# Expert rows of a routed feed-forward layer: the low parts of the second hidden block placed on idle partitions

## The chip, the core and the metric

The program runs on one core of a Trainium2 chip. Its engines work side by side and meet through semaphores: PE (TensorE, matrix products into PSUM; PEld are its weight loads), DVE (VectorE), ACT (ScalarE), POOL (GpSimd, which here also issues the gathers by index) and SP (SyncE, which issues most other transfers). The metric is the device time of one execution in microseconds (us). Before the change three runs took 677.15, 682.48 and 682.58 us.

## The reference, cut to what matters

Two layers act on 8 sequences of 256 rows of 256 channels: attention with a mixture-of-experts feed-forward layer, then linear attention with a ternary feed-forward layer. The change lies in the mixture of experts. Each row chooses 2 of 8 experts, and an expert computes

```
h1 = x @ W1[e]              # 256 -> 176
h3 = x @ W3[e]              # 256 -> 176
y  = (silu(h1) * h3) @ W2[e]   # 176 -> 256
```

The two results of a row are weighted by its gate values and added. The sum over the 176 inner channels of the last product is taken in two blocks, one of 128 channels and one of 48.

## The kernel before, in words

**Exact products from three.** Full-precision products are built from rounded operands. A value v is split into a high part hi, which ACT writes by a rounding copy (`take`), and a low part lo = v - hi, which DVE writes (`split`, line 963). A product then takes three matmuls: hi with the high weights, hi with the low weights, lo with the high weights (lines 1355 to 1357, and 1619 to 1621).

**Tiles and slots.** Rows are sorted by expert into 39 tiles of 128 rows. The function `tiles`, written once for each engine, walks through 44 slots; in slot s

- PE transposes the hidden values of tile s-3 (128x176, padded with zeros to 256 columns) and the gathered input of tile s into one PSUM bank of 512 columns: inputs in columns 0 to 255, the two hidden blocks in 256 to 383 and 384 to 511. In the second block only the first 48 partitions hold channels, the other 80 hold zeros;
- PE multiplies tile s-1 by W1 and W3 (six matmuls of 352 columns, "up"), and tile s-4 by W2 (six matmuls of 256 columns, three for each block, "down");
- ACT writes the high part of the bank (`mh_hi`), a tanh of tile s-1 (`mth`) and the result of tile s-4 (`yt`); DVE writes the low part (`mh_lo`, line 963) and the hidden values of tile s-1 (`mu`, `mhd`, lines 1193 and 1195).

The products of slot s+1 wait for the low part of slot s (`m_lo`). Slots 0 to 13 are interleaved by the string DRAIN with the last attention tiles and the shared expert (`phase_a`); slots 14 to 43 belong to `phase_m`, which from slot 17 on mixes one step of `prep` into each: DVE works out row numbers there, then quantizes the weights of the last layer (`w12q` and `w3q`, lines 1248 and 1249), one pair of instructions in each of nine slots. Around these slots, POOL scatters row numbers and gathers the input tiles (`xt`), SP loads lists of row numbers (`tb_x`) and stores results (`y_rows`); an engine works through its own queue in order.

**Weights.** `pack_weights` puts the rows of W2 into two blocks of 128 partitions; the second block holds 48 rows and zeros. The high and low parts of all weights are made on the chip, before the tiles.

Of the kernel before, what the change touches and what calls it, by code (L numbers as in the profile page):

```python
# [8 lines left out]
F32 = mybir.dt.float32  # L9
# [4 lines left out]
ALU = mybir.AluOpType  # L14
# [3 lines left out]
P = 128  # L18
D = 256
# [40 lines left out]
O_E2 = KD * SHID  # L60
# [38 lines left out]
def build(nc, x, w_a, w_e, w_b, tern12, tern3, rbias, brows, rope0, rope1, eye, tri, etab, out):  # L99
    ctx = ExitStack()  # L100
    with ctx:
        def sb(name, cols, dt=F32, where=ctx):
            return where.enter_context(nc.sbuf_tensor(name, [P, cols], dt))

        def sem(name):
            return ctx.enter_context(nc.semaphore(name))
# [51 lines left out]
        with ExitStack() as inner:  # L158
            we_hi, we_raw = sb("we_hi", W_E, F32R, inner), sb("we_raw", W_E, F32, inner)
        with ExitStack() as inner:  # L160
            sb("we_hi_", W_E, F32, inner)
            we_lo = sb("we_lo", W_E, F32R, inner)
# [47 lines left out]
        with ExitStack() as inner:  # L210
# [12 lines left out]
            mh_hi = [sb(f"mh_hi{i}", 512, F32R, inner) for i in range(2)]  # L223
            mh_lo = [sb(f"mh_lo{i}", 512, F32R, inner) for i in range(2)]
# [17 lines left out]
        bS = [bank_s[:, i * 512:(i + 1) * 512] for i in range(2)]  # L242
# [36 lines left out]
        m_ps, m_hi, m_lo, m_up, m_th, m_hid, m_dn, m_y = (sem(f"m_{n}") for n in ("ps", "hi", "lo", "up", "th", "hid", "dn", "y"))  # L279
# [667 lines left out]
        def _(dve):  # L947
            ops = nc.vector
            steps = itertools.count(1)

            def link(ins):
                ins.then_inc(dve_step, 1)
                dve.wait_ge(dve_step, next(steps))
# [7 lines left out]
            def split(src, hi, dst, s_hi, n_hi, s_lo):  # L961
                dve.wait_ge(s_hi, n_hi)
                ops.tensor_tensor(dst, src, hi.bitcast(F32), ALU.subtract).then_inc(s_lo, 1)  # L963
# [219 lines left out]
            def tiles():  # L1183
                ops.memset(mhd_all[:, :].rearrange("p (i n) -> p i n", i=4)[:, :, INTER:2 * P], 0.0)
                for s in range(M_SLOTS):
                    a, z = (0 if s < NTILE else D), (512 if 0 <= s - HT_LAG < NTILE else D)
                    if a < z:
                        split(bS[s % 2][:, a:z], mh_hi[s % 2][:, a:z], mh_lo[s % 2][:, a:z], m_hi, s + 1, m_lo)
                    i = s - 1
                    if 0 <= i < NTILE:  # L1190
                        dve.wait_ge(m_th, i + 1)
                        ps = bP[i % 2]
                        link(ops.scalar_tensor_tensor(out=mu[i % 2][:, :], in0=mth[i % 2][:, :], scalar=1.0, in1=ps[:, 0:INTER],
                                                           op0=ALU.add, op1=ALU.mult))
                        ops.scalar_tensor_tensor(out=mhd[i % 4][:, 0:INTER], in0=mu[i % 2][:, :], scalar=0.5, in1=ps[:, INTER:SHID],
                                                 op0=ALU.mult, op1=ALU.mult).then_inc(m_hid, 1)
                    yield

            def prep():
# [44 lines left out]
                for j in range(3):  # L1244
                    for i in range(3):
# [5 lines left out]
                        yield  # L1251

            slots = tiles()
            phase_a(front, project, first, attend, tail, output, shared, table, ready, slots)
            phase_m(slots, prep)
# [93 lines left out]
        def _(pe):  # L1349
            def tr(dst, src):  # L1350
                return nc.tensor.transpose(dst, src, ident[:, :])  # L1351

            def exact(ps, hi, lo, w_hi, w_lo, kn, first=True):
                for k in range(kn):
                    nc.tensor.matmul(ps, hi(k), w_hi(k), start=first and k == 0, stop=False)  # L1355
                    nc.tensor.matmul(ps, hi(k), w_lo(k), start=False, stop=False)  # L1356
                    ins = nc.tensor.matmul(ps, lo(k), w_hi(k), start=False, stop=k == kn - 1)  # L1357
                return ins
# [219 lines left out]
            def tiles():  # L1578
                offs = {}
                for s in range(M_SLOTS):  # L1580
                    if s in TABLE_FROM[0:3]:
                        pe.wait_ge(m_tab, TABLE_FROM.index(s) + 1)
                    if s < NTILE:
                        offs[s] = pe.value_load(tb_i[0:1, NTILE + s:NTILE + s + 1], min_val=0, max_val=(EXPERTS - 1) * EPW)
                    ht = s - HT_LAG
                    if s < NTILE or 0 <= ht < NTILE:
                        if s >= 2:
                            pe.wait_ge(m_lo, s - 1)
                        if 0 <= ht < NTILE:
                            pe.wait_ge(m_hid, ht + 1)  # L1590
                            tr(bS[s % 2][:, D:D + P], mhd[ht % 4][:, 0:P])
                            ins = tr(bS[s % 2][:, D + P:512], mhd[ht % 4][:, P:2 * P])
                        if s < NTILE:
                            pe.wait_ge(m_in[s % 4], 16 * (s // 4 + 1))
                            for k in range(KD):
                                ins = tr(bS[s % 2][:, k * P:(k + 1) * P], xt[s % 4][:, k * P:(k + 1) * P])
                        ins.then_inc(m_ps, 1)
                    i = s - 1
                    if 0 <= i < NTILE:
                        e1 = offs[i]  # L1600
                        pe.wait_ge(m_lo, s)
                        if i >= 2:
                            pe.wait_ge(m_hid, i - 1)
                        hi, lo = mh_hi[i % 2], mh_lo[i % 2]
                        exact(bP[i % 2][:, 0:SHID], lambda k: hi[:, k * P:(k + 1) * P], lambda k: lo[:, k * P:(k + 1) * P],
                              lambda k: we_hi[:, bass.ds(e1 + (O_E13 + k * SHID), SHID)],
                              lambda k: we_lo[:, bass.ds(e1 + (O_E13 + k * SHID), SHID)], KD).then_inc(m_up, 1)
                    i = s - DN_LAG
                    if 0 <= i < NTILE:
                        e2 = offs.pop(i)  # L1610
                        pe.wait_ge(m_lo, s)
                        if i >= 2:
                            pe.wait_ge(m_y, i - 1)
                        hi, lo = mh_hi[(s - 1) % 2], mh_lo[(s - 1) % 2]
                        y = bC[i % 2][:, 0:D]
                        for c in range(2):
                            h1, h0 = (m[:, D + c * P:D + (c + 1) * P] for m in (hi, lo))
                            wh, wl = (w[:, bass.ds(e2 + (O_E2 + c * D), D)] for w in (we_hi, we_lo))
                            nc.tensor.matmul(y, h1, wh, start=c == 0, stop=False)
                            nc.tensor.matmul(y, h1, wl, start=False, stop=False)  # L1620
                            ins = nc.tensor.matmul(y, h0, wh, start=False, stop=c == 1)
                        ins.then_inc(m_dn, 1)
                    yield

            def prep():
# [5 lines left out]
                yield  # L1631

            slots = tiles()
            phase_a(front, project, first, attend, tail, output, shared, table, ready, slots)
            phase_m(slots, prep)
# [112 lines left out]
def fold(w):  # L1748
    rows, cols = w.shape
    n = -(-rows // P)  # L1750
    full = np.zeros((n * P, cols), w.dtype)
    full[:rows] = w
    return full.reshape(n, P, cols).transpose(1, 0, 2).reshape(P, n * cols)


def channel_order():
    return np.concatenate([np.arange(0, D // 2, 2), np.arange(1, D // 2, 2), np.arange(D // 2, D)])


def pack_weights(i):  # L1760
    wq = i["L0_attn_W_Q"].T.reshape(D, DH, 4, 2, G).transpose(0, 2, 4, 3, 1).reshape(D, D)
    wk = i["L0_attn_W_K"].T.reshape(D, DH, KV).transpose(0, 2, 1).reshape(D, P)
    wv = i["L0_attn_W_V"].T.reshape(D, DH, KV).transpose(0, 2, 1).reshape(D, P)
    up = np.concatenate([i["L0_ffn_sw1"].T, i["L0_ffn_gate_w"].T, i["L0_ffn_sw3"].T], 1)
    w_a = np.concatenate([fold(np.concatenate([wq, wk, wv], 1)), fold(i["L0_attn_W_O"].T), fold(up), fold(i["L0_ffn_sw2"].T)], 1)
    w_e = np.concatenate([fold(w) for e in range(EXPERTS)
                          for w in (np.concatenate([i["L0_ffn_W1"][e], i["L0_ffn_W3"][e]], 1), i["L0_ffn_W2"][e])], 1)
    order = channel_order()
    win = i["L1_attn_W_in"].reshape(3, D, D)[:, order, :].reshape(3 * D, D).T
    w_b = np.concatenate([fold(win), fold(i["L1_attn_W_out"].T[order])], 1)  # L1770
    return tuple(np.ascontiguousarray(w) for w in (w_a, w_e, w_b))
# [68 lines left out]
```

## Time and profile before

| what | value |
|---|---|
| median of the three runs | 682.48 us (677.15 to 682.58) |
| the profiled execution's own time | 680.26 us |
| span of its trace | 678.4 us |
| mean granted TensorE clock | 0.916 of full speed |
| busy time: PE, PEld | 523.6 us (77%), 421.3 us (62%) |
| busy time: DVE, ACT, POOL | 421.7 us (62%), 278.2 us (41%), 281.2 us (41%) |
| slots of tiles in the trace | from about 345 to 469 us after the span's start |

The busy shares are means over stages with different limits. Durations below come from the profiled execution, whose own time is 2.2 us under the median of the runs. An idle time in brackets stands with the instruction or transfer that ended it. The ends of matmuls are modelled, so their starts are read, not their durations.

### The profile page before, as it was taken

How to read it: one execution, taken by the hardware profiler on the slowest of the kernel's cores; microseconds unless marked ns; L12 is line 12 of the kernel's file. 1: busy time of each engine (PE TensorE's matmuls, PEld its weight loads, DVE VectorE, ACT ScalarE, POOL GpSimd, SP SyncE). 2: the span in 40 equal slices, each digit the busy share in tenths (PEclk: the TensorE clock that was granted, in tenths of full speed). 3: DMA queues.
4: the chain of work that ended last, by engine and by line, in shares of the span. 5: the costliest groups of instructions: out<-in, count | busy, mean ns of one | idle time of the engine just before them, and what ended most of it. 6: DMA issues, size and time to landing. Idle time of an engine off the chain costs nothing.

```text
span 678.4 us, 10481 instructions
## 1 busy us (share of the span) xinstructions
PE 523.6 (77%) x3562; PEld 421.3 (62%) x3562; DVE 421.7 (62%) x1057; ACT 278.2 (41%) x587; POOL 281.2 (41%) x385
## 2 busy tenths in 40 slices
PE   3556878888888889787759797896277888988866
PEld 2433555656475656555449796785266778877765
DVE  4542647767575767575465656893457778777643
ACT  2416363645546373634414355653032334333222
POOL 3454251626464463601252636521675544523200
PEclk9566869999998999999889899999578999999988
DMA  8600000100101010101053345333411101100000
GB/s 294 261 16 17 1 17 16 48 17 9 56 1 48 1 48 1 34 16 32 17 189 92 58 131 168 109 94 134 135 43 31 34 14 49 47 15 17 1 16 31
DMA packets 31636, 40.09 MB, mean 59 GB/s; under 512 B 9664, under 2 KB 27584, under 8 KB 30688
## 3 DMA queue, kind: packets, MB, share of 16 engines
q1 hardware_dynamic: 26304, 25.83, 11.4%
q0 software_dynamic: 4432, 9.33, 5.7%
q10 hardware_dynamic: 848, 4.26, 1.7%
q8 instruction: 30, 0.49, 0.4%
q14 instruction: 22, 0.18, 0.2%
HBM read 27.25 MB, written 12.03 MB: 58 GB/s over the span
## 4 chain that ended last, share of the span: by engine, by line
PE 50%; DVE 19%; ACT 9%; DMA 7%; issue 4%; SPq 2%; POOL 2%; ACTq 1%; another core or an unknown queue 0%; DVEq 0%; POOLq 0%
PE bank_s L1351 4%; PE bank_c L1454 4%; PE bank_c L1435 3%; DVE nmx L1041 3%; PE bank_p L1351 3%; PE bank_s L1485 3%; PE bank_p L1355 3%; DMA tb_x<-row_ids 3%; ACT pT L813 2%; PE bank_g L1355 2%; PE bank_p L1357 2%; PE bank_p L1356 2%; PE bank_g L1357 2%; PE bank_g L1356 2%; DMA xt<-h_rows,tb_x 2%
## 5 line engine op out<-in xcount | busy, mean ns | idle before, releaser
L813 ACT ACTIVATE pT<-bank_s 128x512 f32<-128x512 f32 x128 | 69.4, 595 | 40.8 <-PE bank_s L1485 40.2
L1041 DVE TENSOR_REDUCE nmx<-bank_c 128x2 f32<-128x512 f32 x75 | 51.6, 688 | 34.9 <-PE bank_c L1454 32.7
L641 POOL DMA_INDIRECT xt<-h_rows,tb_x x39 | 37.5, 962 | 40.9 <-PE bank_s L1351 28.5
L538 POOL TENSOR_TENSOR rt<-raw,rope_sb 128x384 f32<-128x384 f32 x14 | 14.0, 1003 | 94.5 <-ACT raw L750 74.5
L1454 PE MATMUL bank_c<-kT,qT 64*128 64x256 f32 x150 | 39.0, 342 | 15.3 <-DVE nmx L1041 14.8
L1454 PEld LDWEIGHTS bank_c<-kT,qT 64*128 64x128 f32 x150 | 23.4, 195 | 37.5 <-DVE nmx L1041 30.3
L1485 PE MATMUL bank_s<-qT,kT 64*128 64x512 f32 x128 | 38.5, 528 | 8.5 <-ACT pT L813 4.6
L681 POOL DMA_INDIRECT yg<-y_rows,row x32 | 31.3, 979 | 26.9 <-DMA y_rows<-yt 18.3
L1355 PE MATMUL bank_p<-we_hi,mh_hi 128*128 x78 | 30.3, 389 | 14.4 <-DVE mh_lo L963 14.1
L1041 DVE TENSOR_REDUCE nmx<-bank_s 128x2 f32<-128x512 f32 x53 | 34.5, 684 | 9.4 <-PE bank_s L1454 5.7
L963 DVE TENSOR_TENSOR mh_lo<-bank_s,mh_hi 128x512 fp32r<-128x512 f32 (+1 forms) x42 | 27.2, 648 | 19.9 <-ACT mh_hi L738 19.8
L1435 PE MATMUL bank_c<-pT,vv 128*32 128x256 f32 x512 | 37.3, 412 | 0.0
L1739 PE MATMUL bank_c<-w3q,fT_hi 128*128 128x256 f32 x96 | 26.3, 308 | 13.3 <-DVE fT_lo L963 13.3
L627 POOL DMA_INDIRECT row_ids<-tok,pos x32 | 31.7, 990 | 9.7 <-issue 8.4
L579 POOL TENSOR_TENSOR we_lo<-we_raw,we_hi 128x1216 fp32r<-128x1216 f32 x8 | 22.2, 2781 | 19.4 <-ACT we_hi L782 19.4
L1739 PEld LDWEIGHTS bank_c<-w3q,fT_hi 128*128 128x128 f32 x96 | 20.1, 209 | 14.7 <-ACT qb L919 8.5
L738 ACT ACTIVATE mh_hi<-bank_s 128x512 fp32r<-128x512 f32 (+1 forms) x42 | 23.8, 566 | 10.6 <-PE bank_s L1351 9.9
L1485 PEld LDWEIGHTS bank_s<-qT,kT 64*128 64x128 f32 x128 | 15.8, 200 | 19.0 <-ACT pT L813 10.7
L1355 PEld LDWEIGHTS bank_p<-we_hi,mh_hi 128*128 128x128 f32 x78 | 15.7, 201 | 18.7 <-issue 18.4
L963 DVE TENSOR_TENSOR fT_lo<-fhd,fT_hi 128x512 fp32r<-128x512 f32 x24 | 16.6, 692 | 16.7 <-ACT fT_hi L738 16.7
L1357 PE MATMUL bank_p<-we_hi,mh_lo 128*128 x78 | 26.4, 339 | 0.0
L1356 PE MATMUL bank_p<-we_lo,mh_hi 128*128 x78 | 26.2, 336 | 0.0
(297 smaller groups left out, 1785.1 us busy)
## 6 DMA issues: line engine op xcount, KB each, us to landing
y_rows<-yt SPq DMA_DIRECT2D x39, 128.0 KB, 1.8
we_raw<-in_w_e SPq DMA_DIRECT2D x4, 1216.0 KB, 13.3
xL<-in_x SPq DMA_DIRECT2D x8, 256.0 KB, 2.9
xW<-in_x SPq DMA_DIRECT2D x8, 256.0 KB, 2.8
h_rows<-hB SPq DMA_DIRECT2D x8, 256.0 KB
x_mid<-xW SPq DMA_DIRECT2D x8, 256.0 KB, 2.2
xB<-x_mid SPq DMA_DIRECT2D x8, 256.0 KB, 4.3
out_y<-xB SPq DMA_DIRECT2D x8, 256.0 KB, 2.1
```

The lines of the kernel that those rows point to most:

```text
L641: ops.indirect_dma_start(xt[i % 4][:, :], None, h_d[:, :], bass.IndirectOffsetOnAxis(ap=tb_x[:, i:i + 1], axis=0)).then_inc(m_in[i % 4], 16)
L813: ops.activation(probs(a, h, tc), bS[h], ACT.Exp).then_inc(a_exp, 1)
L963: ops.tensor_tensor(dst, src, hi.bitcast(F32), ALU.subtract).then_inc(s_lo, 1)
L1041: ops.tensor_reduce(dst, first_bank(b, u).rearrange("p (st n) -> p st n", st=NT), AX.X, ALU.max, negate=True).then_inc(a_max, 1)
L1351: return nc.tensor.transpose(dst, src, ident[:, :])
L1355: nc.tensor.matmul(ps, hi(k), w_hi(k), start=first and k == 0, stop=False)
L1356: nc.tensor.matmul(ps, hi(k), w_lo(k), start=False, stop=False)
L1357: ins = nc.tensor.matmul(ps, lo(k), w_hi(k), start=False, stop=k == kn - 1)
L1435: ins = nc.tensor.matmul(bank_c[32 * j:32 * j + 32, (a % 2) * S:(a % 2 + 1) * S], v_cols(b, tc, 2 * a + h), probs(a, h, tc)[:, g * S:(g + ...
L1454: ins = nc.tensor.matmul(first_bank(b, u)[:, st * S:(st + 1) * S], qT[r, q0:q0 + P], kT[r, a * S:(a + 1) * S], start=True, stop=True)
L1485: nc.tensor.matmul(bS[h], kT[r, a * S + tc * P:a * S + (tc + 1) * P], qT[r, 2 * a * S:(2 * a + 2) * S], start=True, stop=True).then_inc(a_ ...
L1739: nc.tensor.matmul(y, fT_hi[n // 2][:, a:a + P], w, start=n == 0, stop=False)
```

## The change

In the second block of a hidden tile, DVE now writes the low part of partitions 0 to 63 into partitions 64 to 127 of the high tile's own columns 384 to 511, where zeros stood, and the 128-wide split then covers columns 0 to 383 only. One instruction becomes two in each of the 39 slots that carry hidden values. The host packs the last 48 rows of W2 a second time, on partitions 64 to 111. One matmul over 128 partitions then adds hi and lo times the high weights, a second one over 64 partitions adds hi times the low weights: two products for the second block in place of three, five for the down product in place of six.

```diff
@@ def tiles (DVE)
-                        split(bS[s % 2][:, a:z], mh_hi[s % 2][:, a:z], mh_lo[s % 2][:, a:z], m_hi, s + 1, m_lo)
+                        hi, lo, ps = mh_hi[s % 2], mh_lo[s % 2], bS[s % 2]
+                        y = min(z, D + P)
+                        dve.wait_ge(m_hi, s + 1)
+                        if y < z:
+                            ops.tensor_tensor(hi[64:P, y:z], ps[0:64, y:z], hi[0:64, y:z].bitcast(F32), ALU.subtract)
+                        ops.tensor_tensor(lo[:, a:y], ps[:, a:y], hi[:, a:y].bitcast(F32), ALU.subtract).then_inc(m_lo, 1)
@@ def tiles (PE)
-                        for c in range(2):
-                            h1, h0 = (m[:, D + c * P:D + (c + 1) * P] for m in (hi, lo))
-                            wh, wl = (w[:, bass.ds(e2 + (O_E2 + c * D), D)] for w in (we_hi, we_lo))
-                            nc.tensor.matmul(y, h1, wh, start=c == 0, stop=False)
-                            nc.tensor.matmul(y, h1, wl, start=False, stop=False)
-                            ins = nc.tensor.matmul(y, h0, wh, start=False, stop=c == 1)
+                        h1, h0, both = hi[:, D:D + P], lo[:, D:D + P], hi[:, D + P:512]
+                        wh, wl = (w[:, bass.ds(e2 + O_E2, D)] for w in (we_hi, we_lo))
+                        nc.tensor.matmul(y, h1, wh, start=True, stop=False)
+                        nc.tensor.matmul(y, h1, wl, start=False, stop=False)
+                        nc.tensor.matmul(y, h0, wh, start=False, stop=False)
+                        nc.tensor.matmul(y, both, we_hi[:, bass.ds(e2 + (O_E2 + D), D)], start=False, stop=False)
+                        ins = nc.tensor.matmul(y, hi[0:64, D + P:512], we_lo[0:64, bass.ds(e2 + (O_E2 + D), D)], start=False, stop=True)
                         ins.then_inc(m_dn, 1)
@@ host
+def rest_twice(w):
+    twice = np.zeros((P + 64 + len(w) - P, w.shape[1]), w.dtype)
+    twice[0:len(w)] = w
+    twice[P + 64:] = w[P:]
+    return twice
...
-                          for w in (np.concatenate([i["L0_ffn_W1"][e], i["L0_ffn_W3"][e]], 1), i["L0_ffn_W2"][e])], 1)
+                          for w in (np.concatenate([i["L0_ffn_W1"][e], i["L0_ffn_W3"][e]], 1), rest_twice(i["L0_ffn_W2"][e]))], 1)
```

The order of DVE, at a slot in which it also quantizes a piece of the last layer's weights; `t` is the raw weight, `thr` the threshold. Before:

```order
L1249 SCALAR_TENSOR_TENSOR w12q<-t,thr,w12q 128x512
L963 TENSOR_TENSOR mh_lo<-bank_s,mh_hi 128x512
L1193 SCALAR_TENSOR_TENSOR mu<-mth,bank_p 128x176
L1195 SCALAR_TENSOR_TENSOR mhd<-mu,bank_p 128x176
L1248 TENSOR_SCALAR w12q<-t,thr 128x512
```

And with the change (the file's lines have moved by four or five):

```order
L1254 SCALAR_TENSOR_TENSOR w12q<-t,thr,w12q 128x512
L1192 TENSOR_TENSOR mh_hi<-bank_s,mh_hi 64x128
L1193 TENSOR_TENSOR mh_lo<-bank_s,mh_hi 128x384
L1198 SCALAR_TENSOR_TENSOR mu<-mth,bank_p 128x176
L1200 SCALAR_TENSOR_TENSOR mhd<-mu,bank_p 128x176
L1253 TENSOR_SCALAR w12q<-t,thr 128x512
```

A narrow instruction of its own stands ahead of the split, between the weight's piece and `mu`; nothing else on DVE changes its place.

The order of PE from the last up product of a slot to the next slot's transposes. Before:

```order
L1357 MATMUL bank_p<-we_hi,mh_lo 128x352
L1619 ISA
L1619 MATMUL bank_c<-we_hi,mh_hi 128x256
L1620 REGISTER_ALU
L1620 MATMUL bank_c<-we_lo,mh_hi 128x256
L1621 MATMUL bank_c<-we_hi,mh_lo 128x256
L1619 ISA
L1619 MATMUL bank_c<-we_hi,mh_hi 128x256
L1620 REGISTER_ALU
L1620 MATMUL bank_c<-we_lo,mh_hi 128x256
L1621 MATMUL bank_c<-we_hi,mh_lo 128x256
L1584 TENSOR_LOAD tb_i
```

And with the change:

```order
L1362 MATMUL bank_p<-we_hi,mh_lo 128x352
L1623 ISA
L1623 MATMUL bank_c<-we_hi,mh_hi 128x256
L1624 REGISTER_ALU
L1624 MATMUL bank_c<-we_lo,mh_hi 128x256
L1625 MATMUL bank_c<-we_hi,mh_lo 128x256
L1626 ISA
L1626 MATMUL bank_c<-we_hi,mh_hi 128x256
L1627 REGISTER_ALU
L1627 MATMUL bank_c<-we_lo,mh_hi 128x256
L1589 TENSOR_LOAD tb_i
```

The last of the six down matmuls is gone, in each of 39 slots; no other PE instruction moves, and ACT, POOL and SP keep their order.

## Rows read from the trace of the kernel before

**Rows 1.** The page, part 4: shares of the chain that ended last.

```profile
PE 50%; DVE 19%; ACT 9%; DMA 7%; issue 4%; SPq 2%; POOL 2%; ACTq 1%; another core or an unknown queue 0%; DVEq 0%; POOLq 0%
```

**Rows 2.** Busy time by stretch: PE, PEld, DVE, ACT, POOL, clock, DMA share, GB/s.

```profile
442.00:464.00 22.00, 21.88 (x151) 19.94 (x150) 20.25 (x45) 11.94 (x28) 4.74 (x5) 1.00 0.32 85
```

**Rows 3.** Timeline of PE, slots 15 to 17: start, duration, engine, line, instruction, tiles.

```profile
400.74 0.28 PE L1619 MATMUL bank_c<-we_hi,mh_hi 128*128 x1
...
401.45 0.38 PE L1351 MATMUL bank_s<-ident,mhd 128*128 128x128 f32 x2
...
403.56 0.38 PE L1351 MATMUL bank_s<-ident,mhd 128*128 128x128 f32 x2
...
403.91 0.41 PE L1355 MATMUL bank_p<-we_hi,mh_hi 128*128 x1
```

**Rows 4.** Timeline of DVE, one slot with weight quantization and the next one's first row.

```profile
444.37 0.68 DVE L963 TENSOR_TENSOR mh_lo<-bank_s,mh_hi 128x512 fp32r<-128x512 f32 x1
444.97 0.33 DVE L1193 SCALAR_TENSOR_TENSOR mu<-mth,bank_p 128x176 f32<-128x176 f32 x1
445.33 0.34 DVE L1195 SCALAR_TENSOR_TENSOR mhd<-mu,bank_p 128x176 f32<-128x176 f32 x1
445.59 0.48 DVE L1248 TENSOR_SCALAR w12q<-t,thr 128x512 fp32r<-128x512 f32 x1
446.10 0.75 DVE L1249 SCALAR_TENSOR_TENSOR w12q<-t,thr,w12q 128x512 fp32r<-128x512 f32 x1
446.77 0.68 DVE L963 TENSOR_TENSOR mh_lo<-bank_s,mh_hi 128x512 fp32r<-128x512 f32 x1
```

**Rows 5.** Timeline of PE: up products of two slots in the same stretch.

```profile
440.39 0.42 PE L1355 MATMUL bank_p<-we_hi,mh_hi 128*128 x1 [0.87 <-DVE mh_lo L963]
...
445.19 0.42 PE L1355 MATMUL bank_p<-we_hi,mh_hi 128*128 x1
```

**Rows 6.** The chain of waits through the tiles: start, duration, what.

```profile
384.41 6.21 DMA xt<-h_rows,tb_x
...
402.12 0.32 SPq L467
...
406.97 6.08 DMA tb_x<-row_ids
...
419.11 0.70 DVE mh_lo L963
...
428.91 0.61 DVE mh_lo L963
...
431.67 0.38 ACT yt L738
...
433.72 0.69 DVE mh_lo L963
...
466.35 0.43 DVE mh_lo L963
```

**Rows 7.** Timeline of PE, the shared expert's down product, over 96 partitions.

```profile
373.55 0.28 PE L1550 MATMUL bank_g<-wa_hi,sT_hi 96*128 96x256 f32 x1
373.67 0.28 PE L1551 MATMUL bank_g<-wa_lo,sT_hi 96*128 96x256 f32 x1
```

**Rows 8.** Groups by line and shape, DVE: busy us, mean ns of one | idle before.

```profile
L963 DVE TENSOR_TENSOR sT_lo<-bank_g,sT_hi 128x384 fp32r<-128x384 f32 x16 | 8.9, 557 | 5.8 <-ACT sT_hi L738 5.4
```

**Rows 9.** Timeline of DVE: three splits, two of them right behind other work.

```profile
373.77 0.68 DVE L963 TENSOR_TENSOR mh_lo<-bank_s,mh_hi 128x512 fp32r<-128x512 f32 x1
...
402.72 0.69 DVE L963 TENSOR_TENSOR mh_lo<-bank_s,mh_hi 128x512 fp32r<-128x512 f32 x1 [0.72 <-ACT mh_hi L738]
...
458.79 0.68 DVE L963 TENSOR_TENSOR mh_lo<-bank_s,mh_hi 128x512 fp32r<-128x512 f32 x1
```

**Rows 10.** Busy time by stretch, columns as in Rows 2: attention, then slots 22 and 23.

```profile
109.00:112.00 3.00, 2.21 (x25) 1.28 (x26) 1.96 (x3) 0.72 (x2) 0.00 (x0) 1.00 0.00 0
...
421.00:424.00 3.00, 3.00 (x14) 3.00 (x14) 2.67 (x4) 1.75 (x6) 0.33 (x1) 0.50 0.29 83
```

## The prediction

> **What bounds the kernel now.** I read the shares of the chain of waits first. Half of it is PE [rows 1], which invites the sum "39 matmuls fewer, each at its price, all gained". So the next question is which wait ends last in the slots of tiles, and the answer differs from stretch to stretch.
>
> In slots 15 to 18 PE is the bound. The six down matmuls start at 400.74 and the next transposes at 401.45 [rows 3]: 0.71 us, or 0.118 us for one, with no gap between them. The split that the next up product waits for runs from 402.72 to 403.41 [rows 9], and that product starts at 403.91 [rows 3].
>
> Where DVE also quantizes the last layer's weights, DVE is the bound, although the view of busy time by stretch shows PE fuller (21.88 of 22 us, DVE 20.25 [rows 2]). The reader should look at starts. The split starts at 444.37, then `mu` 0.60 later, `mhd` 0.36, the two quantizing instructions 0.26 and 0.51, and the next split 0.67 later, at 446.77 [rows 4]: 2.40 us with no gap. PE needs less: in slots 15 to 18 its whole slot, from one set of transposes to the next, is 2.11 us (401.45 to 403.56 [rows 3]). PE's up product starts at 445.19 [rows 5], 0.14 us after the split's end at 445.05; at 440.39 the trace names the split as the releaser, with 0.87 us of idle time [rows 5]. Elsewhere the modelled ends of the transposes cover the gap, and so PE looks busy and the chain is booked on it.
>
> Two stretches belong to transfers: a gather of `xt` behind the last scatters, 6.21 us from 384.41; then, from SP's store at 402.12, the lists of row numbers, with 6.08 us from 406.97, up to the split at 419.11 [rows 6]. What PE saves inside these is lost again in waiting.
>
> **The change part by part.**
>
> *PE, one matmul less in 39 slots.* Price 0.118 us [rows 3]. The two products over the second block contract over 128 and 64 partitions. Attention's matmuls over 64 partitions work in pairs on both halves of the partitions; the nearest that stand alone have 96, and one starts 0.12 us before its successor [rows 7], as the 128 ones do. Proportional to partitions it would be half, 0.06 us, and 39 times that is an outer bound of 2.3 us more; I take 0.118 as it stands.
>
> *DVE, two instructions for one.* The 512-column split takes 0.69 us [rows 9] and a 384-column one 557 ns [rows 8], so 128 columns cost about 0.13 us and a 128-column instruction some 0.29 us in all. A new pair is thus 0.29 + 0.56 us. What it adds depends on how the instructions follow each other. In one slot both ways are seen [rows 4]: the split lasts 0.68 us and `mu` starts after 0.60, the second quantizer lasts 0.75 and the next split starts after 0.67, an overlap of 0.08; `mhd`, which has to wait for `mu` through a semaphore, starts 0.36 us after an instruction of 0.33, a gap of 0.03.
>
> Lower end, **overlapped**: 0.21 from the narrow start to the wide one, 0.48 to `mu`: 0.69 in place of 0.60, +0.09 us. Upper end, **one after the other** at both new borders: 0.78 from the quantizer's start (+0.11 against 0.67), 0.32 from narrow to wide, 0.48 to `mu`: +0.31 us. For a split that DVE had been waiting for, counted to its end: 0.32 + 0.56 = 0.88 in place of 0.69, +0.19, or overlapped 0.77, +0.08.
>
> I take the upper end. Every DVE group of the trace covers 128 partitions and writes where it reads; each overlap seen is between two of these. The narrow instruction writes on partitions 64 to 127 what it reads on 0 to 63, and the wide one returns to partition 0. The waiting pair (`mu` to `mhd`) is the row nearest to that, since there too the path of one instruction has to be clear before the next. A gain on DVE is excluded: columns and instructions both grow or stay.
>
> The Trainium skill, page "VectorE: DVE Perf Modes", section "Two Vector instructions with no wait between them", says that an instruction whose first input or output begins in another group of 32 partitions than the one used last in that memory starts only when all earlier Vector instructions have finished. By that both new instructions would be held, the narrow one for its output and the wide one for its return; the sum would be the +2.8 us below, and without the rule -0.2 us. No row here shows such a pair.
>
> *The rest.* The weights' second copy lies where zeros were, in transfers and instructions of the same size: nothing. Each queue keeps its order. The longer split delays `mu` and `mhd` behind it and the products that wait for `m_lo`; in slots 11 to 20 this is covered by the 0.36 us between the split's end plus 0.14 and the product's start [rows 3, 9]. Were that cover gone, each slot would grow by at most 0.19, less the 0.118 saved.
>
> **The sum, upper end.**
> - The DVE run: from 433.72 [rows 6] to the split at 458.79 [rows 9] DVE is never idle, and eleven splits stand in it (slots 26 to 36). The first was waited for, +0.19; ten at +0.31: **+3.3 us**.
> - Four more splits on the path: behind the router's work at 373.77 [rows 9] +0.31; 419.11 +0.19; behind the row numbers at 428.91 +0.31; the last two slots, of which one counts, at 466.35 +0.19 [rows 6]: **+1.0**.
> - Matmuls saved where PE is the bound: slot 7, ahead of the last scatters; slots 11 to 15, between the gather's landing at 390.62 and the store at 402.12 [rows 6]; slot 25, whose result ACT takes at 431.67 [rows 6]; slots 37 to 39, behind the last quantizing; and slot 42: eleven at 0.118, -1.3. One more, slot 22, meets the clock at the lower of its two levels (1.2 in place of 2.4 GHz): 14 matmuls fill 3.00 us at a granted 0.50 [rows 10], 0.21 us each. Together **-1.5**.
> - The other 27 saved matmuls lie where a transfer or DVE ends the wait: nothing.
>
> Sum +2.8 us on the profiled execution's own 680.26: 683.1 us. That execution is 2.2 us below the median of the runs, 682.48; on the median the same sum gives 685.3. I forecast the middle, **684 us**.
>
> **The rivals.**
> - *Overlapped pair.* For it: 0.08 us of overlap wherever no semaphore stands between [rows 4]. The run then grows by 11 x 0.09 = 1.0, the four others by 0.08 to 0.09 each, 0.3, and the savings stay at -1.5: -0.2 us, 680.1 on the profiled execution and 682.3 on the median. Chance 0.24.
> - *PE is the bound in all slots.* The chain's 50% [rows 1] and PE's 21.88 of 22 us [rows 2] speak for it, the 0.87 us of idle time that a split ended [rows 5] and the gapless DVE cycle [rows 4] against. Then 39 x 0.118 = -4.6: 675.7 on the profiled execution. Chance 0.05.
> - *Slower: the clock falls.* In the DVE run a slot would last 2.71 us and PE would work 2.0 of it (2.11 less 0.118). If the granted clock went to the lower level there, PE would become the bound: 15 instructions at 0.214 us [rows 10] are 3.2 us, 0.5 more than DVE's cycle, in eleven slots 5.5 us: +8.3 in all, 688.6 on the profiled execution, over 1% slower. It decides only if the clock falls between 434 and 460 us. Against it: in attention PE was busy for 2.21 of 3.00 us, 74% as here, at a granted 1.00 [rows 10]; the low clock at 421 came after PE had stood waiting for the split of 419.11 and the transfers before it [rows 6]. Chance 0.08.
>
> **How the numbers follow.** My forecast (one after the other) has 0.60, the three rivals 0.24, 0.05 and 0.08, and 0.03 is left for something in the transfers. Two medians of this kernel can be told apart from about 1%, 6.8 us. Forecast and overlapped pair lie within it on either base, as does most of the third case; over 1% slower needs the clock or a price above my upper end. So faster 0.03, same 0.87, slower 0.10. The range goes from the overlapped pair on a low run (the lowest of the three was 677.15) to the clock's case: 677.5 to 688.5.
>
> **What would show it.** The changed profile should have down products of five matmuls, 0.59 us from the first to the transposes; a narrow instruction of 0.29 and a wide one of 0.56 us, with the wide one starting about 0.32 after the narrow one (0.21 would mean overlap); a cycle of 2.71 us (2.49) in the slots with quantizing; about 2.0 us in slots 15 to 18; and the same two long transfers in between. PE's clock should read 1.00 from 434 to 460. I am wrong if the cycle there is no longer than 2.40, if it is well over 2.75, or if slots outside the DVE run lengthen.

## The result, and the profile after

The changed kernel took 690.47 us (median of four runs, 689.4 to 691.31) against 679.97 us (677.15 to 682.58) of the kernel before, run beside it: a ratio of 1.0154, 95% interval 1.0108 to 1.0201. The forecast was 684 us, the range 677.5 to 688.5: wrong, and on the slow side. A second set of runs gave 690.42 us and 1.0128 (1.0059 to 1.0196). The ratios here and below compare fast runs alone, that is, without executions that lie over 1.5% above the fastest one of their kernel.

The profiled execution took 691.31 us, its span is 689.5 us, its mean granted clock 0.905. The page's chain shares answer to [rows 1], the stretch where DVE quantizes to [rows 2] (same columns):

```profile
PE 53%; DVE 21%; ACT 9%; issue 4%; DMA 4%; ACTq 1%; POOL 1%; SPq 1%; DVEq 0%; POOLq 0%
```

```profile
446.00:468.00 22.00, 20.25 (x119) 16.48 (x119) 21.08 (x49) 10.24 (x24) 5.68 (x6) 1.00 0.32 90
```

The shares hardly move, although the kernel is 10 us slower. In the quantizing stretch DVE has gained 0.83 us of busy time and PE lost 1.63, at a granted 1.00: DVE bounds it more than before, and the clock did not fall.

**DVE.** The timeline of the same engine in that stretch, answering to [rows 4]:

```profile
446.77 0.28 DVE L1192 TENSOR_TENSOR mh_hi<-bank_s,mh_hi 64x128 fp32r<-64x128 f32 x1
447.07 0.56 DVE L1193 TENSOR_TENSOR mh_lo<-bank_s,mh_hi 128x384 fp32r<-128x384 f32 x1
447.55 0.33 DVE L1198 SCALAR_TENSOR_TENSOR mu<-mth,bank_p 128x176 f32<-128x176 f32 x1
...
448.68 0.75 DVE L1254 SCALAR_TENSOR_TENSOR w12q<-t,thr,w12q 128x512 fp32r<-128x512 f32 x1
449.46 0.28 DVE L1192 TENSOR_TENSOR mh_hi<-bank_s,mh_hi 64x128 fp32r<-64x128 f32 x1
```

0.30 us from the narrow start to the wide one, 0.78 from the quantizer to the narrow one, and a cycle of 2.69 us (446.77 to 449.46) where it was 2.40. PE waits for it as at [rows 5], now for longer:

```profile
447.77 0.42 PE L1360 MATMUL bank_p<-we_hi,mh_hi 128*128 x1 [1.04 <-DVE mh_lo L1193]
```

**PE.** The down product of slots 15 to 17, answering to [rows 3], with the next slot's transposes:

```profile
403.04 0.28 PE L1623 MATMUL bank_c<-we_hi,mh_hi 128*128 x1
...
403.39 0.28 PE L1626 MATMUL bank_c<-we_hi,mh_hi 128*128 x1
403.60 0.38 PE L1627 MATMUL bank_c<-we_lo,mh_hi 64*128 x1
403.91 0.44 PE L1356 MATMUL bank_s<-ident,mhd 128*128 128x128 f32 x2
404.19 0.38 PE L1356 MATMUL bank_s<-ident,xt 128*128 128x128 f32 x2
...
406.24 0.44 PE L1356 MATMUL bank_s<-ident,mhd 128*128 128x128 f32 x2
```

Read the starts. Four matmuls follow each other by 0.12 us; the one over 64 partitions comes 0.21 after its predecessor, and the transposes 0.31 after it. Five matmuls take 0.87 us (403.04 to 403.91), more than the six before (0.71), and a slot lasts 2.33 us (403.91 to 406.24), not 2.11. The weight loads show what happens in between. First those of the changed kernel, then two of the kernel before:

```profile
403.27 0.19 PEld L1626 LDWEIGHTS bank_c<-we_hi,mh_hi 128*128 128x128 f32 x1
403.60 0.18 PEld L1627 LDWEIGHTS bank_c<-we_lo,mh_hi 64*128 64x128 f32 x1
403.91 0.20 PEld L1356 LDWEIGHTS bank_s<-ident,mhd 128*128 128x128 f32 x2
```

```profile
401.21 0.19 PEld L1621 LDWEIGHTS bank_c<-we_hi,mh_lo 128*128 128x128 f32 x1
401.35 0.24 PEld L1351 LDWEIGHTS bank_s<-ident,mhd 128*128 128x128 f32 x2
```

Before, the transposes' load starts at 401.35, a tenth ahead of their start at 401.45 [rows 3], beside the last matmul; an ordinary load starts with the preceding matmul (403.27 for the matmul of 403.39). In the changed kernel the load for 64 partitions, and the one for the transposes behind it, start only with their own matmul: nothing is loaded ahead across the change of size.

At the lower clock the same gaps are longer. The stretch that answers to [rows 10], by windows and on PE:

```profile
426.00:428.00 2.00, 2.00 (x9) 1.96 (x8) 1.05 (x3) 0.41 (x2) 0.00 (x0) 0.50 0.41 126
```

```profile
427.84 0.41 PE L1626 MATMUL bank_c<-we_hi,mh_hi 128*128 x1
428.18 0.56 PE L1627 MATMUL bank_c<-we_lo,mh_hi 64*128 x1
428.68 0.44 PE L1356 MATMUL bank_s<-ident,mhd 128*128 128x128 f32 x2
```

0.34 and 0.50 us, where two whole matmuls would take 0.21 each.

**Where the time went.** Of the 11.05 us between the two profiled executions, 4.1 lie ahead of the router's last step `r_pf`, which starts at 377.76 before and at 381.84 here; already the first split (353.38 against 357.77), ahead of every changed instruction, is 4.4 us late. From `r_pf` to the first `yb` of the second layer it is 121.8 us before and 128.6 here. Inside that "tile stage" three parts come out alike, within 0.02 us, in every profile of the kernel before and of the changed one: six slots where PE is the bound (split 11 to split 17, counted from 0) grew from 13.06 to 13.98 us, the DVE run (split 26 to 36) from 25.07 to 27.85, the last five slots (36 to 41) from 8.49 to 9.41. That makes 4.6 us. The other parts, with the transfers, differ by up to 1.7 us between profiles of the kernel before and of the same kernel with copied weights. The long transfers stand where they stood [rows 6]:

```profile
388.50 6.26 DMA xt<-h_rows,tb_x
411.66 6.42 DMA tb_x<-row_ids
```

### The profile page after: what moved, and what is told of

Read it like the earlier page. It is cut to its first block, busy times and chain, and to the rows that moved or that the text cites. A ratio compares the mean times of both kernels' runs of the same rounds, so it can differ in the third digit from the quotient of the medians.

```text
span 689.5 us, 10442 instructions
## 1 busy us (share of the span) xinstructions
PE 538.1 (78%) x3523; PEld 425.5 (62%) x3523; DVE 428.3 (62%) x1096; ACT 278.6 (40%) x587; POOL 280.9 (41%) x385
## 4 chain that ended last, share of the span: by engine, by line
PE 53%; DVE 21%; ACT 9%; issue 4%; DMA 4%; ACTq 1%; POOL 1%; SPq 1%; DVEq 0%; POOLq 0%
PE bank_s L1356 4%; PE bank_c L1459 4%; PE bank_p L1360 3%; PE bank_c L1440 3%; PE bank_p L1356 3%; PE bank_s L1490 3%; PE bank_g L1360 3%; DVE nmx L1041 3%; PE bank_p L1361 2%; PE bank_p L1362 2%; PE bank_g L1362 2%; PE bank_g L1361 2%; ACT pT L813 2%; PE bank_p L1734 2%; PE bank_p L1735 2%
## 5 line engine op out<-in xcount | busy, mean ns | idle before, releaser
L738 ACT ACTIVATE fT_hi<-fhd 128x512 fp32r<-128x512 f32 x24 | 15.2, 632 | 26.6 <-DVE fhd L1339 26.6
```

Of the source, the lines that this page charges most:

```text
L738: ops.activation(dst, ps, ACT.Copy).then_inc(s_hi, 1)
```

## The experiments

**Theory A:** a change between 128 and 64 partitions in a row of matmuls costs about 0.28 us in each slot, and the pair on DVE 0.29 us wherever DVE is the bound. The rivals B to J are in the expectations. In the table, "slot" is the distance between the transposes of successive slots at about 400 to 410 us, "run" split 26 to 36, "last" 36 to 41, "tiles" `r_pf` to the first `yb`, all in us of the profiled execution; the ratio is of the timed runs to the kernel before run beside them.

| kernel | slot | run | last | tiles | ratio (interval) |
|---|---|---|---|---|---|
| before | 2.11 | 25.07 | 8.49 | 121.8 | |
| before_again | 2.12 | 25.06 | 8.50 | 122.1 | 0.9997 (0.9959 to 1.0034) |
| before_copied_weights | 2.11 | 25.05 | 8.49 | 124.5 | 0.9996 (0.9956 to 1.0035) |
| after | 2.33 | 27.85 | 9.41 | 128.6 | 1.0154 (1.0108 to 1.0201) |
| after_again | 2.33 | 27.84 | 9.41 | 129.1 | 1.0128 (1.0059 to 1.0196) |
| last_over_128 | 2.02 to 2.35 | 27.78 | 8.46 | 127.3 | 1.0078 (1.0022 to 1.0134) |
| last_over_96 | 2.07 to 2.27 | 27.85 | 8.43 | 127.6 | 1.0034 (0.9965 to 1.0103) |
| before_one_over_64 | 2.45 | 24.99 | 10.03 | 129.4 | 1.0100 (1.0046 to 1.0153) |
| before_three_over_64 | 2.45 | 24.84 | 10.06 | 128.8 | 1.0050 (0.9995 to 1.0104) |
| before_five_whole | 2.00 | 25.00 | 8.13 | 125.0 | 0.9986 (0.9925 to 1.0047) |
| copied_hidden_five_whole | 2.00 | 25.02 | 8.33 | 123.0 | 1.0028 (0.9981 to 1.0074) |
| before_split_cut_in_place | 2.12 | 25.55 | 8.54 | 125.7 | 1.0012 (0.9976 to 1.0047) |
| before_narrow_in_place | 2.13 to 2.34 | 29.89 | 9.08 | 130.2 | 1.0133 (1.0080 to 1.0187) |

"Slot", "run" and "last" separate what the ratios can't: single runs of one kernel, timed in one set, lie about 10 us apart. "Tiles" holds the transfers too and is good to 2 or 3 us only, as the three kernels in the first rows show.

**The last matmul over other numbers of partitions.** The changed kernel, one line:

```diff
-  ins = nc.tensor.matmul(y, hi[0:64, D + P:512], we_lo[0:64, ...], ...)
+  ins = nc.tensor.matmul(y, both, we_lo[:, ...], ...)                     # last_over_128
+  ins = nc.tensor.matmul(y, hi[0:96, D + P:512], we_lo[0:96, ...], ...)   # last_over_96
```

> The changed kernel with one edit: the fifth down product runs over all 128 partitions, both (hi above lo) times the low weights, in place of hi times low weights over 64 partitions. It adds lo times low weights, a term of rounding size. Theory A (the weights of a matmul over 64 partitions are not loaded ahead, nor those of the next matmul over 128, so that each slot pays about 0.28 us on PE for the change of size): starts of the down products 0.12 apart throughout, 0.59 us from the first to the transposes in place of 0.87, a slot of 2.0 us in slots 15 to 18, the quantizing slots still 2.69; about 683 us, 7 less than the changed kernel. Rival B (the split in two on DVE is what lengthens the slots, the matmul only follows): about 690 us, slots 15 to 18 still near 2.33.

> The changed kernel with the fifth down product over 96 partitions (hi in 0 to 63, lo in 64 to 95). Theory A with a cost at the step from 128 to 64 alone: no extra gap at 96, as in the shared expert's products, 0.59 us for the five and about 683 us. Rival C (any matmul over less than 128 partitions pays when it stands between whole ones): 0.8 to 0.9 us for the five, about 690 us.

PE's timeline with 128, then with 96:

```profile
404.32 0.28 PE L1626 MATMUL bank_c<-we_hi,mh_hi 128*128 x1
404.44 0.28 PE L1627 MATMUL bank_c<-we_lo,mh_hi 128*128 x1
404.89 0.41 PE L1356 MATMUL bank_s<-ident,mhd 128*128 128x128 f32 x2 [0.17 <-DVE mh_lo L1193]
...
406.79 0.28 PE L1627 MATMUL bank_c<-we_lo,mh_hi 128*128 x1
406.91 0.28 PE L1356 MATMUL bank_s<-ident,mhd 128*128 128x128 f32 x1
```

```profile
403.74 0.28 PE L1626 MATMUL bank_c<-we_hi,mh_hi 128*128 x1
403.86 0.28 PE L1627 MATMUL bank_c<-we_lo,mh_hi 96*128 x1
```

Both gaps are gone: 0.12 us ahead of the fifth matmul and, where nothing is waited for, 0.12 behind it. With 96 the fifth starts as with 128, so rival C falls: not every matmul with fewer than 128 partitions pays. The slots came back only to 2.02 to 2.35, where theory A had 2.0: some start late, and the trace books that on the split (0.17 us above). With the old split, five whole products give slots of 2.00 (before_five_whole, below). The last slots are those of the kernel before (8.46), the run on DVE is that of the changed one. What is left is the cost on DVE. On the totals theory A missed: the medians are 690.86 and 688.89 us, where it had about 683 and the rivals about 690. The ratios, 1.0078 and 1.0034, are lower than the changed kernel's, but their intervals overlap with that of after_again. It is the starts that decide.

**64 partitions in the kernel before,** once or three times in a slot; six products, DVE untouched:

```diff
+  r = slice(0, 64 if c else P)
-  ins = nc.tensor.matmul(y, h0, wh, start=False, stop=c == 1)
+  ins = nc.tensor.matmul(y, h0[r], wh[r], start=False, stop=c == 1)       # one; for three, h1 and wl too
```

> The kernel before with one edit: of its six down products the last (lo times high weights, second block) runs over 64 partitions, where all its channels lie. Nothing changes on DVE. Theory A: 0.28 us more in each slot, slots 15 to 18 at 2.39 in place of 2.11, the quantizing slots still at 2.40 to 2.45; with some dozen to twenty slots bound by PE, 683 to 686 us. Rival B: as before, 680 us.

> The kernel before with all three products of the second block over 64 partitions, one after the other. Theory A (the cost is one of the change of size, into 64 and out of it): 0.28 us a slot, as with one, 683 to 686 us. Rival D (each matmul over 64 partitions pays by itself, about 0.1 to 0.2 us): 0.5 to 0.7 us a slot, slots 15 to 18 at 2.6 to 2.8, quantizing slots about 2.7, about 690 us or more.

PE with one, then with three:

```profile
404.04 0.28 PE L1620 MATMUL bank_c<-we_lo,mh_hi 128*128 x1
404.24 0.38 PE L1622 MATMUL bank_c<-we_hi,mh_lo 64*128 x1
404.56 0.44 PE L1351 MATMUL bank_s<-ident,mhd 128*128 128x128 f32 x2
```

```profile
404.85 0.28 PE L1622 MATMUL bank_c<-we_hi,mh_lo 128*128 x1
405.06 0.38 PE L1620 MATMUL bank_c<-we_hi,mh_hi 64*128 x1
405.28 0.28 PE L1621 MATMUL bank_c<-we_lo,mh_hi 64*128 x1
405.40 0.28 PE L1622 MATMUL bank_c<-we_hi,mh_lo 64*128 x1
405.61 0.44 PE L1351 MATMUL bank_s<-ident,mhd 128*128 128x128 f32 x2
```

Slots of 2.45 us both times: the cost belongs to the change of size, not to each small matmul, and D falls. In the second fence the first small matmul comes 0.21 after its predecessor, the second 0.22 after the first, the third 0.12 after the second, as whole ones do, and the transposes 0.21 behind. That is 0.76 us in place of 0.47 for four steps of 0.118; with one small matmul the two steps take 0.52 (404.04 to 404.56) in place of 0.24. The extra is 0.28 or 0.29 us either way. B falls as well, since DVE is untouched here. The size was a little off: 0.34 us for a slot (2.45 less 2.11) where theory A had 0.28, because the transposes behind the change are also 0.06 further apart (0.27 or 0.28 instead of 0.21 or 0.22). By the ratios the two kernels are 6.8 and 3.4 us slower, around the 3 to 6 that theory A gave.

**Five whole products,** DVE as before. The first kernel leaves the low part of the second block times the high weights out of the result:

```diff
-  nc.tensor.matmul(y, h1, wl, start=False, stop=False)
-  ins = nc.tensor.matmul(y, h0, wh, start=False, stop=c == 1)
+  ins = nc.tensor.matmul(y, h1, wl, start=False, stop=c == 1)
+  if c == 0:
+      nc.tensor.matmul(y, h0, wh, start=False, stop=False)
```

> The kernel before with five down matmuls, all over 128 partitions: the product of the second block's low part with the high weights is left out (so that term is missing from the result), DVE is untouched. Theory A (a whole matmul is worth 0.118 us where PE is the bound): slots 15 to 18 last about 2.0 us, the cycle with quantizing stays at 2.40, the tile stage is 1 to 2 us shorter than the kernel before, the total 0.2% shorter, too little to tell from no change. Rival F (what PE saves is waited away everywhere): tile stage unchanged within 0.5 us.

The second computes everything: ACT holds the 48 hidden columns twice, and the packed weights are high on one half of the partitions, low on the other.

```diff
@@ ACT
+  ops.activation(next(rest), next(rest).bitcast(F32), ACT.Copy).then_inc(m_dup, 1)
...
+  ops.activation(mhd[i % 4][:, P + 64:P + 64 + INTER - P], mhd[i % 4][:, P:INTER], ACT.Copy).then_inc(m_dup, 1)
@@ PE
-  nc.tensor.matmul(y, h1, wl, start=False, stop=False)
+  if c == 0:
+      nc.tensor.matmul(y, h1, wl, start=False, stop=False)
```

> A version that keeps the five products but avoids both costs: ACT copies the 48 hidden columns into a second place before the transposes, so that high parts stand on both halves of the partitions of block 2; the weights there are high on one half and low on the other, one whole matmul takes high times both and a second one low times high; DVE's split is that of the kernel before. Theory A: down product 0.59 us, slots 15 to 18 about 2.0, cycle 2.40, tile stage 1 to 2 us shorter than before, total 0.2% shorter. Rival H (the copy on ACT, a step more between mhd and the transposes, is on the path): slots 15 to 18 at 2.2 us or more, tile stage 0 to 4 us longer.

PE in the first of the two:

```profile
402.32 0.28 PE L1619 MATMUL bank_c<-we_hi,mh_hi 128*128 x1
402.44 0.28 PE L1620 MATMUL bank_c<-we_lo,mh_hi 128*128 x1
402.56 0.38 PE L1351 MATMUL bank_s<-ident,mhd 128*128 128x128 f32 x2
```

A whole matmul less is worth what the prediction said, 0.11 to 0.12 us a slot: slots of 2.00 us in both, so H falls for the slots. But the tile stages, 125.0 and 123.0, are no shorter than the 121.8 to 124.5 of the kernel before (A had 1 to 2 us less, F no change within 0.5: the first kernel misses both). The ratios show no gain, and 0.2% would not show in them. In the second kernel split 11 to 17 took 12.10 us in place of 13.06 (in the first 13.23, since split 12 came 3.25 us after split 11); the stretch from there to split 26, with its 6 us transfer, then took 30.5, against 28.8 to 30.0 in three profiles of the kernel before. The profiled execution of this second kernel took 692.45 us, 6.3 more than the median of its runs, so its tile stage counts for little; its slots are those of the first kernel. No version tried was shown to beat the kernel before.

**The pair on DVE.** The kernel before, the split cut without a change of partitions, and then with a narrow instruction on partitions 64 to 127 that still writes where it reads:

```diff
@@ before_split_cut_in_place
-  split(bS[s % 2][:, a:z], mh_hi[s % 2][:, a:z], mh_lo[s % 2][:, a:z], m_hi, s + 1, m_lo)
+  dve.wait_ge(m_hi, s + 1)
+  if y < z:
+      ops.tensor_tensor(lo[:, y:z], ps[:, y:z], hi[:, y:z].bitcast(F32), ALU.subtract)
+  ops.tensor_tensor(lo[:, a:y], ps[:, a:y], hi[:, a:y].bitcast(F32), ALU.subtract).then_inc(m_lo, 1)
@@ before_narrow_in_place, the line under "if y < z"
+      for p in (64, 0):
+          ops.tensor_tensor(lo[p:p + 64, y:z], ps[p:p + 64, y:z], hi[p:p + 64, y:z].bitcast(F32), ALU.subtract)
```

> The kernel before, its split cut into a narrow instruction of 128 columns over all partitions and one of 384, both writing to the partitions that they read; no copy, six matmuls. Theory A (the pair runs one after the other in the changed kernel because partitions change): here the wide one starts about 0.21 us after the narrow one and the cycle with quantizing is 2.49 us; tile stage +1 us. Rival G (every pair of this size runs one after the other): 0.30 us from start to start, cycle 2.69 us, tile stage +3 us.

> The kernel before, its split cut into three instructions, each writing to the partitions that it reads: 128 columns of partitions 64 to 127, then of 0 to 63, then 384 columns of all. Rival J (a change of the partition at which an instruction begins holds it, even if it writes where it reads): 0.78 us from the second quantizing instruction to the first narrow one, 0.30 from the first narrow to the second, 0.21 from the second to the wide one, cycle 2.76 us (0.78 + 0.30 + 0.21 and the 1.47 from the wide one on to the quantizer). Theory A in the form that I gave it (what holds is that the instruction writes to other partitions than it reads): 0.67, 0.21 and 0.21, cycle 2.56 us.

DVE's timeline, first cut in place, then with the narrow ones:

```profile
448.14 0.28 DVE L1192 TENSOR_TENSOR mh_lo<-bank_s,mh_hi 128x128 fp32r<-128x128 f32 x1
448.35 0.55 DVE L1193 TENSOR_TENSOR mh_lo<-bank_s,mh_hi 128x384 fp32r<-128x384 f32 x1
...
449.94 0.75 DVE L1254 SCALAR_TENSOR_TENSOR w12q<-t,thr,w12q 128x512 fp32r<-128x512 f32 x1
450.61 0.28 DVE L1192 TENSOR_TENSOR mh_lo<-bank_s,mh_hi 128x128 fp32r<-128x128 f32 x1
```

```profile
449.01 0.54 DVE L1194 TENSOR_TENSOR mh_lo<-bank_s,mh_hi 128x384 fp32r<-128x384 f32 x1
...
450.09 0.60 DVE L1254 TENSOR_SCALAR w12q<-t,thr 128x512 fp32r<-128x512 f32 x1
450.72 0.75 DVE L1255 SCALAR_TENSOR_TENSOR w12q<-t,thr,w12q 128x512 fp32r<-128x512 f32 x1
451.50 0.59 DVE L1193 TENSOR_TENSOR mh_lo<-bank_s,mh_hi 64x128 fp32r<-64x128 f32 x2
452.02 0.54 DVE L1194 TENSOR_TENSOR mh_lo<-bank_s,mh_hi 128x384 fp32r<-128x384 f32 x1
```

In place, the wide instruction starts 0.21 us after the narrow one, the narrow one 0.67 after the quantizer, and the cycle is 2.47 (expected 2.49): the same two pieces that run one after the other in the changed kernel overlap here, and G falls by the starts (the tile stage, 125.7 us, can't decide between A's +1 and G's +3). With the narrow instructions the first starts 0.78 after the quantizer, and the wide one 0.52 after the first. The two narrow ones share one row; the same view from 451.8 on shows the second by itself:

```profile
451.81 0.28 DVE L1193 TENSOR_TENSOR mh_lo<-bank_s,mh_hi 64x128 fp32r<-64x128 f32 x1
```

That is 0.31 from the first narrow one to the second and 0.21 from there to the wide one, as J had it. So a change of the starting partition holds an instruction even where it writes to what it reads, and the reason in the prediction, that it writes elsewhere, was too narrow. J's cycle of 2.76 us was added wrongly: in place of its 1.47 it is 1.59 by the starts from 448.35 to 449.94 in the kernel with the split cut in place, which gives 2.88. Six of the eight cycles last 2.88 or 2.89. The one shown lasts 3.01 (449.01 to 452.02) and one other 2.97: in these two the first quantizing instruction lasts 0.60 and 0.57 instead of 0.48, which stays unexplained.

**What is ahead of the tiles.** The two kernels once more, and the kernel before with the copied weights, which there meet zeros:

```diff
@@ before_copied_weights, pack_weights
-  ... i["L0_ffn_W2"][e])], 1)
+  ... rest_twice(i["L0_ffn_W2"][e]))], 1)
```

> The kernel before, unchanged, profiled beside the runs below. By theory A (the change of matmul size costs 0.28 us in each slot, and the pair on DVE 0.29 us where DVE is the bound) all that the change costs arises in the tiles, so the way to the first tile should last as long here, give or take 4 us, as in the changed kernel (r_pf at 378 to 382 us), and the tile stage, from r_pf to the first result row written, 121.8 us give or take 1.5. By a rival E (the changed kernel is already late before its tiles, because the second copy of weights makes loading or attention slower) the first tile should start about 4 us earlier here than in every profile of a kernel with the copied weights.

> The changed kernel, unchanged, profiled and timed once more. Theory A (the tiles carry the cost: about 2.8 us in the DVE run, about 0.2 us in each slot where PE is the bound, more at the low clock): slots 15 to 18 at 2.33, the cycle with quantizing at 2.69, tile stage 128 to 129 us against 122 of the kernel before, total 1.0 to 1.5% slower. Rival I (part of the 1.5% was the luck of few runs): total under 1% slower, and the way to the first tile as long as in the kernel before.

> The kernel before, with the last 48 rows of W2 packed a second time where zeros stood; they meet zeros of the hidden tile, so the result stays. Theory A (the copy costs nothing): r_pf at 378 to 382 us, tile stage 122 us, total within 0.4% of the kernel before. Rival E (copied weights make the part before the tiles later): r_pf about 3 us later, at 383 to 385 us, total about 0.4% slower.

The router's last step in these three, in the same order:

```profile
380.94 0.18 DVE L1118 TENSOR_TENSOR r_pf<-bank_g,base 128x16 f32<-128x16 f32 x1 [0.84 <-PE bank_g L1567]
```

```profile
383.02 0.17 DVE L1118 TENSOR_TENSOR r_pf<-bank_g,base 128x16 f32<-128x16 f32 x1 [1.10 <-PE bank_g L1572]
```

```profile
376.33 0.17 DVE L1118 TENSOR_TENSOR r_pf<-bank_g,base 128x16 f32<-128x16 f32 x1 [0.83 <-PE bank_g L1567]
```

With the copied weights it came earliest of all, earlier than theory A had it (378 to 382): E falls. The kernel before varies by itself from 377.8 to 380.9. The changed one came later both times (381.8 and 383.0), and five profiles are too few to tell whether the change has a part in that; the first split, ahead of every changed instruction, starts at 353.4 and 357.1 in the kernel before, at 352.8 with the copied weights, and at 357.8 and 356.0 in the changed one. The tile stage is 128.6 and 129.1 changed, 121.8 and 122.1 before, and 124.5 with the copied weights, where theory A had 122 (there the gather of `xt` took 7.88 us in place of 6.21 and 6.33): 6.0 us between the means. The ratio of after_again, 1.0128, is what theory A gave; its interval starts at 1.0059, so rival I is not excluded by it.

## Why the prediction was wrong

- **The step that failed** is "PE, one matmul less in 39 slots", at the sentence that prices a product over 64 partitions by rows of 96 [rows 7], "as the 128 ones do". By last_over_96 a matmul over 96 partitions does start like one over 128; one over 64 between whole ones does not. A slot bound by PE became 0.22 us longer (2.11 to 2.33) where it was to be 0.118 shorter: 0.34 for the change of size and back, less 0.12 for the matmul saved. Its "outer bound", half a matmul's price, had no room for that; neither had any rival. Its own sign of being wrong, "if slots outside the DVE run lengthen", is what came.
- **The price stood in the trace of the kernel before.** The prediction set attention's matmuls over 64 partitions aside as pairs on both halves. Those of line 1454 are not all so: `scores` issues two on the same half, and in eight places two of them stand alone between transposes over 128 partitions. One of these:

```profile
107.40 0.50 PE L1454 MATMUL bank_c<-kT,qT 64*128 64x256 f32 x2
107.83 0.66 PE L1351 MATMUL bank_p<-ident,qs 128*128 128x128 f32 x4
```

```profile
107.83 0.42 PEld L1351 LDWEIGHTS bank_p<-ident,qs 128*128 128x128 f32 x4
```

From the first of the two to the transposes it is 0.43 us, in all seven such places at a granted 1.00, where two whole matmuls of 256 columns take 0.24; and the transposes' weights load with them at 107.83, not ahead. The steps of 0.22 and 0.21 in before_three_over_64 make the same 0.43.

- **A rule that the prediction left out speaks against the change.** The Trainium skill, page "TensorEngine Tiling (Array Packing)", section "Key Properties", says that changing the tiling mode drains TensorE, and its section "Available Configurations" lists 64 rows as a mode of its own beside 128. The trace fits this: weights are not loaded ahead at either border (403.60 and 403.91), and 96 partitions, for which the list has no mode, run as 128 do. The page gives no price; the runs give 0.34 us. What TensorE does in the gap, no run shows.
- **DVE was right.** One after the other, 0.30 us from start to start (0.32 forecast), a cycle of 2.69 us (2.71). The run grew by 2.78 us from its first split to its last; the term was +3.3, of which 0.2 was for the last split's own length, outside that distance from start to start. The Trainium skill, page "VectorE: DVE Perf Modes", section "Two Vector instructions with no wait between them", has an instruction held until the earlier ones have finished when it begins in another group of partitions. The runs agree with it, against the overlapped rival: in place 0.21, with another group 0.30 and 0.78.
- **The savings of -1.5 us** in twelve slots became losses: 12 x 0.22 = +2.6, of which two stretches are measured (+0.92 for split 11 to 17, +0.92 for 36 to 41). With +2.8 for the run and the +1.0 for four more splits, which no run measures alone, the sum is +6.4 us (0.5 of it, slot 7 and the split at 373.77, ahead of `r_pf`), against the 6.0 us between the tile stages. That agreement is no proof: by the same count before_one_over_64 would grow by 12 x 0.34 = 4.1 us, and its tile stage grew by 6.6 over the mean of the kernels before, 122.8. The error in that one price is 4.1 us of the sum; it takes the forecast from 684 to 688 us, the edge of the range. What lies beyond that is under Open.
- **Clock:** 1.00 in every stretch read from 440 to 469, so the slower rival was wrong. On the path the low clock met one slot as before, where two matmuls now take 0.84 us instead of 0.43 (0.34 + 0.50 against 2 x 0.21).
- **Cover:** "27 saved matmuls lie where a transfer or DVE ends the wait: nothing" held in the DVE run for the gain (25.00 us in before_five_whole against 25.07); in the stretches with transfers the profiles differ by more than the gain. For the loss it held in part: in before_one_over_64 PE's slots there last 2.45 us (transposes at 452.04 and 454.49) and DVE's cycle stays at 2.40 (splits at 451.62 and 454.02). PE falls behind by 0.05 us a slot, too little in ten slots to stop DVE, and the run takes 24.99 us. It comes due right behind: from split 36 to 37 it is 2.06 us there, 1.47 before. The other cover, the 0.36 us that were to hide the longer split in slots 11 to 20, was not enough once PE's cost was gone: slots of 2.02 to 2.35 in last_over_128 against 2.00 with the old split. In the changed kernel PE's longer slot hides it.
- **Open:** the medians are 10.5 and 8.4 us apart, the tile stages 6.0. The lower ends of the intervals (7.3 and 4.0 us) leave little or nothing between them, but 2.4 to 4.5 us of the medians' difference have no place in the profiles. The changed kernel's first slots lie ahead of `r_pf`; whether they hold a part of it can't be told, since the way to `r_pf` varies by 3.2 us in the kernel before alone.

## What to carry to other kernels

Price a matmul by its neighbours, not by itself: a 64-partition matmul between 128-partition ones cost more here than the whole one that it saved, while padding it to 96 or 128 cost no more than a whole one. When a saving is planned on one engine, look for a row that has the new shape between the same neighbours, in every phase of the kernel (attention had one here), and let the bound include a loss as long as none is found. And a saved matmul pays only where PE is the bound: five whole products made such slots 0.11 us shorter, and in the kernel's time no gain could be told.

## What the runs showed of the hardware

- Across a change between 128 and 64 partitions the weights of the next matmul are not loaded ahead: 0.21 us in place of 0.12 to the first small one, 0.31 or 0.32 from a single small one back to a whole one at the higher clock, 0.34 and 0.50 at the lower. With three small ones in a row it is 0.21 into the first, 0.22 from the first to the second, 0.12 to the third and 0.21 out: the cost is one of the change, not of each small matmul. With 96 partitions in place of 64 the cost is gone.
- A Vector instruction that starts at another group of partitions than its predecessor waits for it even when it writes where it reads: 0.31 us from start to start behind an instruction of 0.29, and 0.78 behind one of 0.75. Between instructions that start at the same partition it is 0.21 behind one of 0.28, and 0.67 behind one of 0.75.
- The same program reached `r_pf` at 377.8 and at 380.9 us. Stretches between landmarks, without transfers in them (a run of 25.05 to 25.07 us in three profiles), resolve differences that medians of totals don't.
